# The state-space stage of a hybrid block: a loop over pairs of images written out for all 16

### Which function is being tuned?

```python
def _mamba3(x, in_proj, conv_w, conv_b, A_log, dt_bias, D, norm_w, out_proj):
    b, l, _ = x.shape
    zxbcdt = x @ in_proj
    z, xbc, dt = jnp.split(zxbcdt, [D_INNER, D_INNER + CONV_DIM], axis=-1)
    xp = jnp.pad(xbc, ((0, 0), (K - 1, 0), (0, 0)))
    conv = sum((xp[:, i:i + l, :] * conv_w[:, i] for i in range(K))) + conv_b
    xbc = jax.nn.silu(conv)
    xh, Bm, Cm = jnp.split(xbc, [D_INNER, D_INNER + D_STATE], axis=-1)
    xh = xh.reshape(b, l, NHEADS, HEADDIM)
    dt = jax.nn.softplus(dt + dt_bias)
    A = -jnp.exp(A_log)
    y = _ssd(xh, dt, A, Bm, Cm) + xh * D[None, None, :, None]
    yg = y.reshape(b, l, D_INNER) * jax.nn.silu(z)
    yn = yg * jax.lax.rsqrt(jnp.mean(yg * yg, -1, keepdims=True) + EPS) * norm_w
    return yn @ out_proj
...
h_f = _mamba3(x, fwd...)
h_b = _mamba3(x[:, ::-1, :], bwd...)[:, ::-1, :]
return h_f + h_b
```

### What was edited?

All 16 images are written out in the programs of SP, PE, ACT and DVE. The image number is then a Python number, so every count and address is a constant; the instructions of an image, their order, and what each waits for are the same.

```diff
         def images(eng, body):
-            body(0, 0, True)
-            body(1, 1, True)
-            with eng.Fori(1, B // 2 - 1) as i:
-                for u in range(2):
-                    body(i * 2 + u, u, True)
-            body(B - 2, 0, True)
-            body(B - 1, 1, False)
+            for b in range(B):
+                body(b, b % 2, b < B - 1)
```

### What does the profiler show before the change?

The page is one execution under the profiler, slowest core; times in us unless marked ns, Lnnn a source line. Parts: engine busy times, 40 slices in busy tenths (PEclk is TensorE's granted clock), DMA queues, the critical chain, the costliest instruction groups (busy, mean ns, idle before and its releaser), DMA issues. The chain is left out here.

```text
span 6034.7 us, 116925 instructions
## 1 busy us (share of the span) xinstructions
PE 5112.0 (85%) x43065; PEld 2331.4 (39%) x43065; DVE 4408.9 (73%) x7274; ACT 2924.7 (48%) x4592; POOL 313.3 (5%) x146
## 2 busy tenths in 40 slices
PE   4667766865999999999999976988999999998698
PEld 2444435531223332223333223434444444444344
DVE  7888774555878888877888715857877877786577
ACT  1323333530566666666666653035655655565300
POOL 0232210000000000000000010000000000000100
PEclk6988888985899999999999997999999999998799
DMA  1000000035000000000000020011111111113201
GB/s 50 2 2 2 2 2 34 23 93 137 1 25 15 15 15 15 15 28 15 15 15 15 17 54 9 0 66 34 36 27 40 35 28 40 34 28 66 51 0 43
DMA packets 59150, 172.33 MB, mean 29 GB/s; under 512 B 33025, under 2 KB 37121, under 8 KB 51969
## 3 DMA queue, kind: packets, MB, share of 16 engines
q1 hardware_dynamic: 57680, 158.13, 10.2%
q10 hardware_dynamic: 912, 6.69, 0.5%
HBM read 97.00 MB, written 67.57 MB: 27 GB/s over the span
## 5 line engine op out<-in xcount | busy, mean ns | idle before, releaser
L955 DVE TENSOR_REDUCE attn_block_max<-PS 128x1 f32<-128x448 f32 x2800 | 1549.3, 617 | 344.8 <-PE PS L857 340.5
L941 ACT ACTIVATE attn_probs<-PS,attn_sigma 128x896 f32<-128x896 f32 (+1 forms) x1456 | 1349.6, 976 | 651.6 <-PE PS L888 641.7
L857 PE MATMUL PS<-attn_keys,attn_queries 96*128 96x448 f16 x2800 | 1011.0, 368 | 75.0 <-DMA attn_queries<-queries_d 61.5
L888 PE MATMUL PS<-attn_queries,attn_keys 98*128 98x448 f16 x2800 | 957.1, 357 | 38.3 <-ACT attn_probs L941 31.0
L902 PE MATMUL PS<-attn_probs,attn_values 128*32 128x448 f32 x5600 | 755.5, 556 | 2.3 <-ACT attn_probs L941 2.3
L857 PEld LDWEIGHTS PS<-attn_keys,attn_queries 96*128 96x128 f16 x2800 | 272.8, 97 | 907.2 <-DVE attn_block_max L955 710.7
L2119 ACT ACTIVATE mamba_ex<-PS 128x448 f32<-128x448 f32 x896 | 437.2, 539 | 154.2 <-PE PS L1970 146.5
L2336 DVE TENSOR_TENSOR mamba_mix<-mamba_ex,mamba_gs 128x896 f32<-128x896 f32 x448 | 486.4, 1086 | 33.3 <-ACT mamba_ex L2119 10.6
L396 PE MATMUL PS<-ffn_xe,ffn_const 128*128 128x448 f32 x896 | 419.6, 552 | 21.0 <-DVE ffn_xe L533 19.9
L888 PEld LDWEIGHTS PS<-attn_queries,attn_keys 98*128 98x128 f16 x2800 | 261.5, 98 | 277.0 <-ACT attn_probs L941 138.0
L533 DVE TENSOR_TENSOR ffn_xe<-N,PS 128x448 f32<-128x448 f32 x448 | 266.9, 619 | 101.2 <-PE PS L387 78.9
(11 more groups left out here) (293 smaller groups left out, 7263.6 us busy)
## 6 DMA issues: line engine op xcount, KB each, us to landing
mamba_taps<-tokens_d SPq DMA_DIRECT2D x64, 392.0 KB, 6.8
out_d<-mamba_out SPq DMA_DIRECT2D x32, 392.0 KB
mamba_add_val<-out_d SPq DMA_DIRECT2D x16, 784.0 KB, 33.8
attn_keys<-keys_d SPq DMA_DIRECT2D x16, 588.0 KB, 5.1
attn_queries<-queries_d SPq DMA_DIRECT2D x16, 588.0 KB, 7.2
sums_d<-attn_result SPq DMA_DIRECT2D x16, 404.2 KB
values_d<-prep_vt SPq DMA_DIRECT2D x16, 400.0 KB, 4.4
attn_values<-values_d SPq DMA_DIRECT2D x16, 400.0 KB, 7.4
```

The source lines that it names most:

```text
L857: pe.matmul(ring_bank(n)[:, 0:CH], queries[u][0:PARTS, n // NCH * P:(n // NCH + 1) * P], keys[u][0:PARTS, n % NCH * CH:(n % NCH + 1) * CH] ...
L888: mm = pe.matmul(PS[:, 2 * ((s + u) % 2) + k % 2, 0:CH], keys[u][:, k * P:(k + 1) * P], queries[u][:, s // PAIRS * CH:(s // PAIRS + 1) * C ...
L941: act.activation(probs[:, (c + u) % 2, p % 4, 0:n, :], PS[:, bank:bank + n, 0:CH], ACT.Exp, scale=sigma[:, 0:1]).then_inc(probs_ready, 1)
L955: dve.tensor_reduce(block_max[:, n // NCH, n % NCH:n % NCH + 1], ring_bank(n)[:, 0:CH], AX.X, ALU.max).then_inc(ring_used, 1)
```

### What were the times without the change?

| | us |
|---|---|
| median of 3 runs | 6038.0 |
| the profiled execution | 6036.47 |
| its span in the trace | 6034.7 |
| PE busy in it | 5112.0 (85%) |
| DVE busy in it | 4408.9 (73%) |
| ACT busy in it | 2924.7 (48%) |

### What was predicted before the run?

The pace of one image through PE, ACT and DVE was taken to bound the stage. Twelve images at 86.16 us, 1033.9 instead of 1096.3, save 62.4 us: 6038.0 - 62.4 = 5975.6, say 5976 us, between 5965 and 5992.

### What happened to the run time?

The kernel now needs 1.0% less time.

With all images written out the kernel took 5978.55 us (median of 4 runs, 5977.78 to 5981.38), beside 6040.81 us before (median of 4 runs, 6031.78 to 6046.05): the ratio is 0.9899, with a 95% interval of 0.9882 to 0.9916, and the medians lie 62.3 us apart.

A forecast was written before the change was run, and what follows sets the result against it.

The forecast's parts named there:

- The price of a jump: At the loop's jump back: 97.75 us a step against 86.83, so 10.92 us each, 54.6 us for five.
- The register arithmetic: In the waits inside the loop: 0.67 us an image, 8.0 us for twelve, goes away.
- The pace of straight code: Images written out already run at 86.16 us a step (image 1 to 2), expected for all twelve.
- Nothing is added to an image: Twelve loop images, written out, get no new work: 1033.9 us instead of 1096.3, 62.4 us less.
- The refilling: After a jump: engines' pipeline filling again, with the clock's fall, makes the rest of 10.92 us beyond PE's 3.42 and 2.44.
- The way to the other side: Fetching the longer program stalls each of twelve images by 10.92 us: 69 us slower, 6107 us; chance of slower 0.02.

### Why was the prediction right?

The main cause of the gain is the jump back of the loop, five times in the stage. Before, a step from one image to the next took 97.75 us with a jump in it and 86.83 without; with all written out no step takes more than 86.50. A loop of the same images that is passed once, so that it never jumps but keeps every count in a register, took 5987.77 us, against 6038.68 for the kernel before in the same comparison and 5978.55 with everything written out. What such a jump costs is, for the greatest part, PE's wait for the code at the target and the half clock behind it.

- **The price of a jump.** The prediction took 10.92 us as the difference of two steps in the trace of before, and 5 x 10.92 = 54.6 us for all. The one-pass loop ran 50.9 us faster, with a kernel before that scatters from 6026.38 to 6043.5 us. The traces are sharper: its twelve steps took 55.1 us less than before. Some 0.7 us of that is one image fewer in registers, which leaves 54.4 us for the five jumps. Held.
- **The register arithmetic.** It was put at 0.67 us an image, 8.0 us for twelve. The one-pass loop has eleven such images, for which this gives 7.4 us; its steps took 6.6 us more than written out (mostly 86.7 to 86.9 us each against 86.15), and the whole kernel 9.2 us more. Held, within what the scatter allows. With PE alone in registers a step is 86.26 us, and with SP, ACT and DVE in registers 86.72: it is not PE's arithmetic that counts, though PE is the busiest engine. The prediction had not said whose it was.
- **The pace of straight code.** The step of 86.16 us from image 1 to 2 was said to lie outside the loop's turns. Its end is already in the first turn, since image 2 is in the loop. That did no harm: the step from image 0 to 1, which lies wholly outside, took 86.15 us.
- **Nothing is added to an image.** The twelve steps written out were put at 1033.9 us and took 1034.57, so 61.7 us went where 62.4 were expected. Held. Two of them took 86.50 us instead of 86.15, for which no cause was found.
- **Only PE's idle time was named, and the rest of the 10.92 us was put to refilling and the clock.** The trace at the first jump shares it out: 5.86 us of idle PE, and then over 10 us of full work at a granted clock of 0.50, by an estimate about 5 us lost. So the clock held. The refilling was only argued: these two terms already make up the 10.92 us, as far as the estimate goes, and leave it next to nothing.
- **The way to the other side.** The prediction weighed that the longer program would stall by its fetching, for 6107 us, and gave it little. It did not happen: no step written out is above 86.50 us, and in straight code the idle time of PE without a shown cause, 29.6 us before the exponents' products, is 0.0. The instruction queues even moved less, 6.99 MB (5.60 and 1.39) against 7.52 (5.91 and 1.61), for the loop's body was fetched again in every turn: 21 packets of PE's code a turn, where two written-out images bring 17 or 18.
- **Why a jump stops an engine** the prediction did not say. Announcing the jump ahead of time, with the loop as it was, took the steps with a jump from 97.2 to 98.0 us down to 88.4 to 91.6 us, and the kernel to 6002.69 us. In the loop as it was, a packet of PE's instruction queue arrives within each of its two stops at the first jump; with the jump announced it arrives ahead of the stop. So the greatest part of the stop is the time until the code at the target is there. The Trainium skill, "Runtime: NRT & Kernel Launch", section "Instruction fetch mechanics", has this rule: instructions are loaded ahead in sequence only, and a taken branch to a target outside the two pages held waits for the target's page. The runs here agree for a jump that is not announced, with 5.86 us of idle PE in two pieces and stops of over 2 us on ACT and DVE; for an announced one the measurement differs from "in sequence only" and decides: a packet came ahead of the stop, and PE was idle for only 1.42 to 1.89 us.

The price of the jumps and that of the registers, 54.6 and 8.0, add up to 62.6 us; the forecast took 62.4, the difference of the twelve steps. The time itself was put at 5976 us from a median before of 6038.0; it was 5978.55, and the median before, with the fourth run, 6040.81: the difference, 62.3 against the 62.4 expected, is nearer than the scatter of the kernel before allows one to claim, and that is luck: the interval of the ratio leaves room for some 51 to 71 us. What was really foreseen is the 61.7 us of the twelve steps.

What stays open: why the second piece of PE's code was not there with the first (PE stops twice, 3.42 and 2.44 us, with a packet in each stop), what the 1.4 to 1.9 us are that stay when the jump is announced, and why the clock fell after some short stops and not after others. No run isolated any of them.

### What carries over to other kernels?

A loop with a large body costs at every jump back what no busy time shows: look for an event that comes once an iteration, list its starts, and compare steps with and without the jump; here that gave the gain of these steps to 0.7 us before anything was changed (62.4 us against 61.7). Pieces of the same code that are written out ahead of the loop and behind it are a free experiment on what straight code will do. Writing out one engine's program alone brings only part of it, since the others' stops hide behind the longest one. Where code size forbids writing out, announcing the jump recovered 36 of some 60 us here; more images to a turn would mean fewer jumps, which was not tried.

### What did the runs show of the hardware?

- A jump back stopped PE for 3.2 to 3.7 and then 2.3 to 2.8 us (5.48 to 6.52 together) and DVE for 2.3 to 2.7 us, over the five jumps of the kernel before; ACT's stop, seen with PE alone written out, was 2.1 to 2.3 us. These overlap, and only the longest is paid for: with PE's jump alone left, a step with a jump still took 97.9 us.
- A packet of PE's instruction queue, some 16 KB (5.91 MB in 361 packets), came within PE's first stop at each of the five jumps, and ahead of the stop at all five with the jump announced.
- What follows a stop can cost as much as the stop. Behind the 5.86 us PE ran at a granted clock of 0.50 (1.2 GHz) for over 10 us though it was busy all the time. Behind shorter stops it went either way: with the jump announced, 1.42, 1.67, 1.80 and 1.89 us idle kept the clock at 1.00 and 1.68 us lost it; with PE alone written out, 1.44 to 1.56 us lost it and 1.72 us kept it. The fall made a step longer by 2.7 us (91.3 against 88.64) to 3 us (91.55 against about 88.6).
- Written out, the stage had its instructions fetched with 0.53 MB less than as a loop, in 46 fewer packets (512 against 558). Not all of that is the jumps: the one-pass loop, with registers but no jump, took 529 packets, so 29 of the 46 go with the jumps and 17 with the register instructions.
